# An axial transformer on one core: closing steps reordered, weight loads moved, and four transfers shared by two queues

**Profile.** One profiled execution on the slowest core, in us unless ns is written; L12 is line 12 of the kernel. 1 busy time (PEld: TensorE's weight loads), 2 busy tenths in 40 slices (PEclk: granted clock), 3 DMA queues, 4 the chain that ended last, 5 costly groups with the idle time before them and its releaser, 6 DMA issues.

```text
span 2005.8 us, 57925 instructions
## 1 busy us (share of the span) xinstructions
PE 1806.5 (90%) x22080; PEld 1577.5 (79%) x22080; DVE 1235.2 (62%) x2536; ACT 1263.9 (63%) x3140; POOL 723.4 (36%) x1373
## 2 busy tenths in 40 slices
PE   5688899999878889999978889999987888999997
PEld 3577688988767679898967767998887776888886
DVE  4656667776435666777634566777653566676752
ACT  2455577777545567787744556878764555777772
POOL 4566223232236532323225633233222662232320
PEclk9799999999889999999989999999998999999999
DMA  5133100000023300000103320000001323000100
GB/s 119 32 85 81 45 9 13 10 6 19 14 71 88 79 24 9 14 9 2 28 17 95 93 53 13 10 10 10 6 24 41 101 74 94 9 14 9 41 13 17
DMA packets 82802, 75.46 MB, mean 38 GB/s; under 512 B 21072, under 2 KB 73304, under 8 KB 82520
## 3 DMA queue, kind: packets, MB, share of 16 engines
q1 hardware_dynamic: 82520, 71.65, 13.5%
HBM read 18.13 MB, written 3.15 MB: 11 GB/s over the span
## 4 chain that ended last, share of the span: by engine, by line
PE 71%; DVE 7%; ACT 7%; issue 5%; POOL 4%; DMA 4%; SPq 3%; ACTq 0%; DVEq 0%; POOLq 0%
PE ps L718 13%; PE ps L700 9%; PE ps L662 8%; PE ps L600 6%; PE ps L550 6%; PE ps L706 5%; PE ps L621 4%; PE ps L556 4%; PE ps L635 3%; PE ps L654 3%; SPq L452 3%; PE ps L569 3%; PE ps L497 2%; DMA ptt<-p 2%; POOL kbd L1248 2%
## 5 line engine op out<-in xcount | busy, mean ns | idle before, releaser
L1248 POOL TENSOR_SCALAR kbd<-k,mask 128x256 f32<-128x256 f32 (+1 forms) x1024 | 413.2, 425 | 286.5 <-ACT q L1071 286.4
L718 PE MATMUL ps<-w,gt 128*128 128x192 f32 x1536 | 273.7, 336 | 6.8 <-ACT ot_all L1111 4.7
L718 PEld LDWEIGHTS ps<-w,gt 128*128 128x128 f32 x1536 | 255.0, 194 | 13.6 <-ACT ot_all L1111 5.5
L892 DVE TENSOR_TENSOR h<-h,ps 128x384 f32<-128x384 f32 x192 | 105.7, 551 | 256.9 <-PE ps L718 177.1
L927 DVE TENSOR_REDUCE sm<-p 128x12 f32<-128x768 f32 (+1 forms) x192 | 182.4, 950 | 129.3 <-ACT p L1095 129.1
L908 DVE TENSOR_REDUCE mx<-ps 128x12 f32<-128x768 f32 (+1 forms) x192 | 181.8, 947 | 118.1 <-PE ps L600 117.6
L1095 ACT ACTIVATE p<-p 128x768 f32<-128x768 f32 x192 | 156.4, 839 | 113.0 <-DVE p L919 112.1
L1239 POOL TENSOR_TENSOR rstd_t<-ve_t,mhalf 128x2 f32<-128x2 f32 x64 | 44.9, 702 | 505.0 <-DVE ve_t L863 505.0
L700 PEld LDWEIGHTS ps<-x,w 128*128 128x128 f32 x1536 | 180.9, 196 | 38.4 <-ACT x L1055 34.6
L700 PE MATMUL ps<-x,w 128*128 128x128 f32 x1536 | 193.3, 284 | 13.3 <-ACT x L1055 13.3
L600 PE MATMUL ps<-kbd,q 64*32 64x128 f32 (+1 forms) x4608 | 201.4, 316 | 4.1 <-DVE p L919 3.5
(11 more groups left out here) (98 smaller groups left out, 3545.9 us busy)
## 6 DMA issues: line engine op xcount, KB each, us to landing
ptt<-p SPq DMA_DIRECT2D x256, 96.0 KB
ostage<-ot_all SPq DMA_DIRECT2D x64, 192.0 KB, 2.6
stage<-xt_all SPq DMA_DIRECT2D x64, 128.0 KB, 2.0
stage<-xt_all SPq DMA_DIRECT2D x128, 32.0 KB, 1.9
h<-in_x SPq DMA_DIRECT2D x8, 384.0 KB, 6.1
xt_all<-in_x SPq DMA_DIRECT2D x1, 3072.0 KB, 12.5
out<-h SPq DMA_DIRECT2D x16, 192.0 KB, 2.0
w<-in_L_conv_W SPq DMA_DIRECT2D x4, 576.0 KB
```

The source lines that it names most:

```text
L718: mm = pe.matmul(bank(O0, t * D, (t + 1) * D), gt[g.u][:, m, t * P:(t + 1) * P], w2[:, m, :], start=(m == 0), stop=(m == MT - 1))
L1248: ins = pool.tensor_scalar(kb[:, j, :], k[:, :], mask[:, j:j + 1], 0.0, ALU.mult, ALU.add)
```

**Timings so far.**

| what | value |
|---|---|
| time, median of 3 runs | 2008.95 us (2007.02 to 2010.78) |
| profiled execution: time, span | 2007.53 us, 2005.8 us |
| busy PE, PEld, DVE, ACT, POOL | 1806.5, 1577.5, 1235.2, 1263.9, 723.4 us |
| mean granted clock of TensorE | 0.965 |
| time attention, 120 to 165 us: PE, ACT, DVE busy | 40.26, 24.53, 26.59 of 45 us, clock 1.00 |
| space attention, 300 to 345 us: PE busy | 45.00 of 45 us, clock 1.00 |
| end of the first layer, 525 to 540, 540 to 555, 555 to 570 us: PE busy | 13.11, 11.23, 10.51 of 15 us, clock 0.85, 0.89, 0.79 |

**Task.**

```python
x = x + block_stack(group_norm(x))        # x: (2, 32, 64, 192) float32
# D = 192, 12 heads of 16, 4 layers, FFW = 768
def block(h, p):                          # one layer, scanned 4 times
    x = layer_norm(h, ln_t_scale, ln_t_bias)
    h = h + axial_attn(x, Wq_t, Wk_t, Wv_t, Wo_t, bo_t, 'time')    # over T = 32
    x = layer_norm(h, ln_s_scale, ln_s_bias)
    h = h + axial_attn(x, Wq_s, Wk_s, Wv_s, Wo_s, bo_s, 'space')   # over L = 64
    x = layer_norm(h, ln2_scale, ln2_bias)
    ff = gelu(x @ W1 + b1) @ W2 + b2
    return h + ff
```

**Modification.**

1. A closing step computes its values soon after the scores, puts the later hidden blocks of the MLP into the score banks instead of X0 and X1, and does the down projection after the turns. In a closing step without space weights the space output projection follows the new keys. ScalarE copies the MLP's input and the second half of the space weights ahead of the exponential.
2. New waits of TensorE guard these banks: time scores of groups 1 and 2 wait for the gelu, time projections of groups 2 and 3 for the copied rows.
3. VectorE normalises the space input right after its statistics when no MLP runs.
4. The output, up and down weights are loaded at time groups 5, 6 and 7 of every layer (before: ahead of the first layer, then at groups 0, 2 and 3), the next layer's time weights (or the input's reload) at space group 2 instead of 0.
5. Of the four transfers into ptt SyncE issues two and ScalarE two.

```diff
@@ -137,9 +137,10 @@
         self.old_t, self.old_s = (self.of(self.old, kind) for kind in "ts")
         self.old2_t = self.of(self.old2, "t")
 
-        soon = not self.mlp and not (self.new_s and self.new.c >= 2)
+        soon = not (self.mlp and self.now_s) and not (self.new_s and self.new.c >= 2)
         beside = self.new and not self.new.apart
         self.closing = self.mlp and not self.now_s
+        self.alone = self.closing and not self.old_s
         self.v_soon, self.v_late = beside and soon, beside and not soon
 
     @staticmethod
@@ -329,6 +330,19 @@
                 load_split(queue, name, l, wqk[kind], wqk_tail[kind], at, lo, hi, done)
             load_split(queue, v, l, wv[kind], wv_tail[kind], 0, 0, D, done)
 
+        def set_apart(queue, g, seqs):
+
+            queue.wait_ge(ptc_done, g.N + 1)
+            apart(queue)
+            if g.has(1):
+                queue.wait_ge(av_mm, g.tile(0))
+            else:
+                queue.wait_ge(s_const, 2)
+            apart(queue)
+            for s in seqs:
+                rows = slice(s * T, (s + 1) * T)
+                queue.dma_start(ptt[rows, s, :], pr[g.u][1][rows, :]).then_inc(s_ptt, 16)
+
         def opening_bank(c):
 
             return (Y0, Y1)[c % 2]
@@ -371,9 +385,9 @@
                   .then_inc(s_wm, 16)
                 sp.dma_start(b2[:, :], w["b2"][bass.ds(l, 1), :].to_broadcast([P, D])).then_inc(s_wm, 16)
 
-            def load_next_layer(s):
-
-                if s.now_s and s.now.c == 0:
+            def load_weights(s):
+
+                if s.now_s and s.now.c == 2:
                     l = s.now.l
                     sp.wait_ge(v_mm, l * LAYER_ATT + GROUPS)
                     apart(sp)
@@ -386,32 +400,20 @@
                     sp.wait_ge(v_mm, l * LAYER_ATT)
                     apart(sp)
                     load_qkv(sp, "s", l, s_wb)
-                if s.now_t and not s.now.first and s.now.c in (0, 2, 3):
+                if s.now_t and s.now.c in (5, 6, 7):
                     l = s.now.l
-                    if s.now.c == 0:
-                        sp.wait_ge(wo_mm["t"], l * GROUPS)
-                        apart(sp)
-                        load_wo("t", l)
-                    elif s.now.c == 2:
-                        sp.wait_ge(wo_mm["s"], l * GROUPS)
-                        apart(sp)
-                        load_wo("s", l)
-                        sp.wait_ge(w1_mm, l * (2 * GROUPS))
-                        apart(sp)
+                    sp.wait_ge(x_cp["t"], l * GROUPS + GROUPS)
+                    apart(sp)
+                    if s.now.c == 5:
+                        for kind in "ts":
+                            load_wo(kind, l)
+                    elif s.now.c == 6:
                         load_up(l)
                     else:
-                        sp.wait_ge(w2_mm, l * GROUPS)
-                        apart(sp)
-                        sp.wait_ge(b2_done, l * GROUPS)
-                        apart(sp)
                         load_down(l)
 
             load_qkv(sp, "t", 0, s_wt)
             load_qkv(sp, "s", 0, s_wb)
-            for kind in "ts":
-                load_wo(kind, 0)
-            load_up(0)
-            load_down(0)
 
             def stage_time(g):
                 if g.has(2):
@@ -438,27 +440,14 @@
                 sp.dma_start(ostage[g.u][0:CH, :, :], ot_all[0:CH, :, bass.ds(g.n * GTOK, GTOK)])\
                   .then_inc(s_ostage[g.u], 16)
 
-            def set_apart(g):
-
-                sp.wait_ge(ptc_done, g.N + 1)
-                apart(sp)
-                if g.has(1):
-                    sp.wait_ge(av_mm, g.tile(0))
-                else:
-                    sp.wait_ge(s_const, 2)
-                apart(sp)
-                for s in range(TSEQ):
-                    rows = slice(s * T, (s + 1) * T)
-                    sp.dma_start(ptt[rows, s, :], pr[g.u][1][rows, :]).then_inc(s_ptt, 16)
-
             def step(s):
                 if s.next and s.next.kind == "t":
                     stage_time(s.next)
                 if s.coming:
                     stage_space(s.coming)
                 if s.old_t:
-                    set_apart(s.old)
-                load_next_layer(s)
+                    set_apart(sp, s.old, (0, 1))
+                load_weights(s)
 
             stage_time(Group(0, "t", 0, 0))
             all_layers(sp, step)
@@ -513,9 +502,9 @@
                 pe.wait_ge(x_cp["t"], g.n - 1)
                 turn("t", g, dst)
 
-            def turn_end(g, new):
+            def turn_end(g, new, closing):
                 pe.wait_ge(xnd["t"], ln_count("t", g) + 1)
-                pe.wait_ge(qk_cp, new.att + 1)
+                pe.wait_ge(v_cp if closing else qk_cp, new.att + 1)
                 turn("t", g, X0)
 
             def turn_end_alone(g):
@@ -545,6 +534,9 @@
                     pe.wait_ge(x_cp["s"], g.N + 1)
                 if g.has(1):
                     pe.wait_ge(v_cp, g.att)
+                if g.kind == "t" and g.c in (2, 3) and not g.first:
+
+                    pe.wait_ge(x_cp["t"], g.l * GROUPS + GROUPS - 5 + g.c)
                 for m in range(3):
                     for t in range(GT):
                         pe.matmul(bank(X0 + t, m * P, (m + 1) * P), wqk[g.kind][:, m * P:(m + 1) * P],
@@ -582,6 +574,9 @@
             def scores_time(g):
 
                 scores_ready(g)
+                if g.c in (1, 2) and not g.first:
+
+                    pe.wait_ge(gelu_done, g.l * GROUPS - 2 + g.c)
                 if g.has(1):
                     pe.wait_ge(sub_done, g.tile(0))
                     apart(pe)
@@ -678,10 +673,11 @@
                     pe.wait_ge(gelu_done, g.N)
                 out_projection("s", g, os_[g.u], Y0)
 
-            def hidden(m, t):
-                return bank(Y0 + t, m * P, (m + 1) * P) if m < 4 else bank(X0 + t, (m - 2) * P, (m - 1) * P)
-
-            def mlp_main(g, proj, prev_proj, new, end):
+            def hidden(m, t, closing):
+                return (bank(Y0 + t, m * P, (m + 1) * P) if m < 4 else
+                        bank((S0 if closing else X0) + t, (m - 2) * P, (m - 1) * P))
+
+            def mlp_main(g, proj, prev_proj, now, new, end, closing):
                 pe.wait_ge(x_cp["2"], g.N + 1)
                 pe.wait_ge(s_wm, (g.l + 1) * (16 * WM_DMAS))
                 if proj:
@@ -689,7 +685,9 @@
                 elif prev_proj:
                     pe.wait_ge(x_cp["s"], prev_proj.N + 1)
                 for m in range(MT):
-                    if m == 4:
+                    if m == 4 and closing:
+                        pe.wait_ge(sub_done, now.tile(1) + 1 if now else LAYERS * LAYER_ATT * GT)
+                    elif m == 4:
                         if new:
                             pe.wait_ge(qk_cp, new.att + 1)
                         else:
@@ -697,14 +695,13 @@
                         if end:
                             pe.wait_ge(x_cp["t"], ln_count("t", end) + 1)
                     for t in range(GT):
-                        pe.matmul(hidden(m, t), w1[:, m * P:(m + 1) * P], x3[:, t * P:(t + 1) * P],
+                        pe.matmul(hidden(m, t, closing), w1[:, m * P:(m + 1) * P], x3[:, t * P:(t + 1) * P],
                                   start=m in (0, 4), stop=False, skip_group_check=True)
 
-            def mlp_tail(g, blocks):
+            def mlp_tail(g, blocks, closing):
                 for m in blocks:
                     for t in range(GT):
-                        mm = pe.matmul(hidden(m, t), w1_tail[tail(t), m * P:(m + 1) * P], x3[tail(t), GTOK:GTOK + P],
-                                       start=False, stop=True, skip_group_check=True)
+                        mm = pe.matmul(hidden(m, t, closing), w1_tail[tail(t), m * P:(m + 1) * P], x3[tail(t), GTOK:GTOK + P], start=False, stop=True, skip_group_check=True)
                 mm.then_inc(w1_mm, 1)
 
             def mlp_down(g, old2):
@@ -720,7 +717,7 @@
                 mm.then_inc(w2_mm, 1)
 
             def step(s):
-                if s.mlp:
+                if s.mlp and not s.alone:
                     out_projection_space(s.mlp)
                 if s.prev_proj:
                     turn_space(s.prev_proj)
@@ -733,6 +730,8 @@
                     qk_tail(s.new)
                     if s.new.apart:
                         v_tail(s.new)
+                if s.alone:
+                    out_projection_space(s.mlp)
                 if s.proj and not s.mlp:
                     out_projection_time(s.proj)
                 if s.old_s and not s.mlp:
@@ -752,31 +751,31 @@
                     weights_v_time(s.old2)
                 if s.proj and s.mlp:
                     out_projection_time(s.proj)
+                for g in s.opening[:1]:
+                    turn_opening(g, Y1)
+                if s.mlp:
+                    turn_mlp(s.mlp)
+                if s.mlp and s.end:
+                    turn_end(s.end, s.new, s.closing)
                 if s.closing:
```

(35 more changed lines are left out.)

**Predicted.** It took the ptt transfers and the softmax loop to hold the time steps, and TensorE's waits the layer ends. 9 + 38 - 14 + 4 = 37 us gain, so 1972 us, range 1945 to 2004 us.

**After the run.** New time over old: 1.0293, so slower.

The changed kernel takes 2069.0 us (2063.3 to 2074.33) beside 2009.87 us before: the ratio is 1.0293, with a 95% interval of 1.0262 to 1.0325, so it is slower by about 59 us.

The account below looks back on a forecast made before the run.

Parts of the forecast that it names:

- Moved loads and earlier normalising cancel: Moved weight loads and VectorE's earlier normalising of the space input: taken to cancel, with no size given for either.
- The time loops gain 9 us: Time stage: two transfers per queue shorten issuing, then the softmax loop sets the step; 0.2 us in some 44 steps.
- ScalarE's issues ahead of the exponential: Time steps: exponential 0.8 us later in 44 steps, 35 us; a third of closing gain left, 2025 us; slower 0.10.
- The closing order gains 28 us: Layer end: waits shrink 11.45 us a layer, 38 us; new waits cost 14 us, the clock gives back 4 us.

**Why the prediction was wrong: the moved weight loads were taken to cost nothing.**

**Main cause.** The up and down weight loads were moved from the long steps at the start of a layer's time attention (over 13 us), where the small transfers behind them had 12 us until their use, into groups 6 and 7, where a step lasts 7 us. The up load comes first in SyncE's queue, and the small stage transfers that feed the next projection stand behind it: the last landed 11.15 us after its issue, with a median of 1.9 us. TensorE waited 10.63 us, and its granted clock then stood at 0.50, the level of 1.2 GHz, until about 154 us. Time groups 7 and 8 grew from 53.3 to 103.6 us over the four layers, 50 of the 62 us by which the span grew. With only these loads (and the output weights') put back, these groups fell to 55.5 us and the changed kernel's ratio to the kernel before from 1.0293 to 1.0122; with only these loads moved in the kernel before, the time rose by 48 us (2052.59 us beside 2004.54 us).

The late part is small. Of the 48 parts in which the three stage transfers land, 42 came within 2 us of the last issue and 6 only 9 us later, right behind the second half of the up load (384 KB, the same 64 rows twice). In the kernel before that load alone kept two of the sixteen DMA engines at work (a DMA share of 0.13) until 10.7 us after its issue; no down load came on top of it there. So the 1440 KB of the moved loads are not what counts most, but the 384 KB that only two engines carry. No kernel was run with this load spread over more engines, so what that gives is open; the reading rests on the landing records.

The Trainium skill, DMA: Bandwidth & Descriptors, section "Queues, rings and completion order", says that the descriptors of one queue on one DMA engine are consumed in ring order; by that rule, a small transfer's part waits behind a large one's on the same engine, and the trace agrees (the last 6 of 48 parts, 11.15 us after issue). The section "Issuing engines are not separate DMA queues" says that transfers from any engine share the same 16 DMA engines; with these loads issued by ScalarE, TensorE's wait was still 4.51 us and the last 6 parts of the next stage transfers still came 4.7 us behind the others, which agrees with it.

**Moved loads and earlier normalising cancel (the step that failed).** The prediction gave this one sentence and no sum. Both lose: in the steps named, 50 us for the loads and 11 us for the normalising. The normalising of the space input waits for GpSimd's inverse deviation, and VectorE, ahead of the maximum of the scores, waits with it; the maximum started 1.76 us after the variance instead of 0.20 us. The exponential is late by that, and the copies of ScalarE behind it too. With the normalising back in its place, groups 14, 15 and space group 0 took 129.6 us instead of 140.5 us and the ratio to the kernel before was 1.0227 instead of 1.0293.

**The time loops gain 9 us.** Splitting the four transfers of the turned weights between two queues was to save 0.2 us in each of 44 steps. The mechanism was right as far as it goes: the shorter issue (1.37 us instead of 3.55 us) let the softmax loop set the step, at 6.96 us. The gain is not shown. The 20 steps of groups 9 to 13 took 2.6 us less than before (136.0 instead of 138.6 us), but the five kernels with all four transfers issued by SyncE, the kernel before among them, took between 132.7 and 140.7 us there, and the changed kernel with just that put back 132.7 us.

**ScalarE's issues ahead of the exponential.** The prediction named this as the way to a slower kernel, at 0.8 us in each of 44 full steps and 2025 us in all, a sum whose terms it didn't give. In those steps it didn't happen: the issues ended at 173.72 us and the subtraction at 174.14 us. It happened in time groups 2 and 3 instead, where the multiplication that ScalarE must await comes late. There the exponential and the output copy came later, the down projection waited 4.22 us instead of 1.66 us and took 5.82 us instead of 4.14 us. With the transfers back on SyncE these groups took 15.7 us less over the four layers, and the ratio was 1.0181 instead of 1.0293.

**The closing order gains 28 us (38 less 14, and 4 for the clock).** Near to right. With only the closing order (and the projection weights two groups later) the kernel took 1981.0 us, ratio 0.9867, about 26 us less than before. The make-up was off: the starts of the time attention gained 31.4 us, and the last layer, which was to gain a third of a layer's saving, lost 6.6 us. The turn there waits 3.90 us for the normalised input with the ready down projection behind it; the rest is open, and a kernel with the old order was once 3.1 us longer there too.

So against 26 us of gain from the closing order stand 48 us for the loads (moved alone in the kernel before), 18 to 22 us for ScalarE's issues and 11 to 13 us for the normalising (each put back alone): +51 to +57 us, and measured were +59 us. The parts don't simply add: put back alone in the changed kernel, the loads gave 35 us by the medians, and with that the sum is 38 to 44 us.

Space groups 1 to 3 are 8 us longer with the whole change (229.0 instead of 220.8 us). The moved loads are not needed for it (228.7 us with them put back, 220.6 us with them alone). The early normalising without ScalarE's issues (227.7 us) and ScalarE's issues without it (228.9 us) each leave it there, and without both it is gone (221.4 us). Why is open.

**What to carry to other kernels.**

Before a load is moved to another step, see in the trace how long it takes to land where it stands, and set that against the time from issue to use of the small transfers that come right behind it: a mean DMA share of 0.13 can be two busy engines, and a transfer has landed only when its last part has. An in-order engine that takes up a wait (here ScalarE for the issue, VectorE for the inverse deviation) may be free in the steady steps and costly in the irregular ones, so each kind of step is to be looked at. And a sum that has one sentence for a whole part of the diff has that part unpriced.

**What the runs showed of the hardware.**

Issuing one of the transfers into ptt took ScalarE 0.54 us in the median and SyncE 0.59 us, with both issuing side by side. A load of 384 KB that repeats 64 rows occupied two of sixteen DMA engines, at 52 GB/s, and kept the parts of later transfers on them back by 6 to 10 us; issued from another engine's queue it still kept them back by 3 to 5 us. The broadcast load of 96 KB behind the down weights took SyncE 2.90 us to issue in the changed kernel, 1.72 us in the kernel before and, from ScalarE, 0.43 us; what holds it is not shown.
